# The attention context through DRAM scratch: 17 rows of a head in four transfers for 32 rows in one

## The edit

The scratch is laid out as group, head, 17 rows, tokens, and not as group, 128 rows, tokens. A store and a load are four transfers each, one for a head, of its 17 rows alone. Since 15 of each 32 rows of `cx` are then not loaded, VectorE clears `cx` once at the start of the stage, and the first load waits for that. The semaphore counts follow.

```diff
@@ -688,7 +688,7 @@
         @block.sync
         def _(sp):
             sp.dma_start(ident_f[:], ident_d).then_inc(ident_in, 16)
-            sp.sem_inc(ctx_out, 16)
+            sp.sem_inc(ctx_out, 16 * GROUP)
 
 
             sp.sem_inc(v_in[0], 32)
@@ -713,7 +713,9 @@
 
             def store(b, g, n, it):
                 hold(sp, passed, o_copied, n * TILES + it + 2)
-                sp.dma_start(ctx_d[g, :, bass.ds(b * TOKENS + it * TILE, TILE)], ctx_sb[:]).then_inc(ctx_out, 16)
+                for h in range(GROUP):
+                    sp.dma_start(ctx_d[g, h, :, bass.ds(b * TOKENS + it * TILE, TILE)],
+                                 ctx_sb[32 * h:32 * h + VW, :]).then_inc(ctx_out, 16)
 
             def body(b, g, n, left):
 
@@ -730,7 +732,7 @@
                 store(b, g, n, TILES - 1)
 
             groups(sp, lambda: shift_load(0, 0), body)
-            sp.wait_ge(ctx_out, 16 * GROUPS * BATCH * TILES + 16)
+            sp.wait_ge(ctx_out, 16 * GROUP * (GROUPS * BATCH * TILES + 1))
 
         @block.tensor
         def _(pe):
@@ -838,7 +840,7 @@
 
             def context(n, it):
                 act.wait_ge(pv_done, n * STEPS + ((it + 1) * CHUNKS + PB))
-                act.wait_ge(ctx_out, n * (16 * TILES) + (it * 16 + 16))
+                act.wait_ge(ctx_out, n * (16 * GROUP * TILES) + (it + 1) * 16 * GROUP)
                 nc.scalar.copy(ctx_sb[:], o_ps[:, 0:TILE]).then_inc(o_copied, 1)
 
             def body(b, g, n, left):
@@ -984,6 +986,7 @@
         w_turned, w_copied = sem("f_w_turned"), sem("f_w_copied")
         ready = sem("f_ready")
         var_done, rstd_steps, sd_done = sem("f_var_done"), sem("f_rstd_steps"), sem("f_sd_done")
+        cx_cleared = sem("f_cx_cleared")
         cx_in = [sem(f"f_cx_in{p}") for p in range(2)]
         h_in = [sem(f"f_h_in{p}") for p in range(2)]
         out_done = [sem(f"f_out{p}") for p in range(2)]
@@ -1032,21 +1035,27 @@
                     if from_unit(u, 2):
                         sp.wait_ge(S["c_ready"], u - 1)
                         sp.sem_inc(passed, 1)
-                    sp.dma_start(cx[:, p, :, :], ctx_d[:, :, bass.ds(u * TILE, TILE)].rearrange("g r t -> r g t")).then_inc(cx_in[p], 16)
+                    for h in range(GROUP):
+                        sp.dma_start(cx[32 * h:32 * h + VW, p, :, :],
+                                     ctx_d[:, h, :, bass.ds(u * TILE, TILE)].rearrange("g r t -> r g t")).then_inc(cx_in[p], 16)
 
                 def constants():
                     for dst, src in ((aw1, io["aw1"]), (aw2, io["aw2"]), (aa1, io["aa1"]), (aa2, io["aa2"]), (w1, io["w1"]), (w2, io["w2"]),
                                      (b1, io["b1"]), (s2r, io["aw2r"]), (b2r, io["b2r"])):
                         sp.dma_start(dst[:], src).then_inc(consts_in, 16)
 
-                units(sp, lambda: sp.dma_start(ident[:], ident_d).then_inc(ident_in, 16), load, third=constants)
+                def first():
+                    sp.dma_start(ident[:], ident_d).then_inc(ident_in, 16)
+                    sp.wait_ge(cx_cleared, 1)
+
+                units(sp, first, load, third=constants)
 
             @block.tensor
             def _(pe):
                 pe.wait_ge(ident_in, 16)
 
                 def body(u, p):
-                    pe.wait_ge(cx_in[p], (u - p) // 2 * 16 + 16)
+                    pe.wait_ge(cx_in[p], (u - p) // 2 * (16 * GROUP) + 16 * GROUP)
                     if from_unit(u, 2):
                         pe.wait_ge(S["att_done"], u - 1)
                     for s in range(SUBS):
@@ -1132,7 +1141,12 @@
                         context(u + 1, 1 - p)
                     statistics(u, p)
 
-                units(dve, lambda: context(0, 0), body, scales, whole_weights)
+                def first():
+
+                    nc.vector.memset(cx[:], 0.0).then_inc(cx_cleared, 1)
+                    context(0, 0)
+
+                units(dve, first, body, scales, whole_weights)
 
                 dve.wait_ge(S["kept"], UNITS)
                 nc.vector.tensor_scalar(var, var, EPS, None, ALU.add).then_inc(var_done, 1)
@@ -1370,7 +1384,7 @@
     v_d = nc.dram_tensor("v_scratch", [ALL, HEADS * VW], FP32).ap()
     g_d = nc.dram_tensor("g_scratch", [3, DEG * HEADS, TOKENS], BF16).ap()
     kb_d = nc.dram_tensor("kb_scratch", [32, TOKENS], BF16).ap()
-    ctx_d = nc.dram_tensor("ctx_scratch", [GROUPS, 128, ALL], FP32).ap()
+    ctx_d = nc.dram_tensor("ctx_scratch", [GROUPS, GROUP, VW, ALL], FP32).ap()
     with ExitStack() as shared:
 
         A, B = ([shared.enter_context(nc.sbuf_tensor(f"{n}{g}", [128, PAIRS, SETS, PADDED], BF16)) for g in range(2)] for n in "AB")
```

## What the kernel has to compute

```python
h = L0_tok_ref(x, W, b)                     # patches to tokens, + positions
h = h + L0_attn_ref(layernorm(h), ...)      # softmax(q k^T / 4 + Chebyshev bias) v, 12 heads
h = h + L0_ffn_ref(layernorm(h), ...)       # 192 -> 768 -> 192, quantised to integers, GELU
```

## Where the time went without the edit

| what | us |
|---|---|
| median of three runs (lowest, highest) | 5844.01 (5836.37, 5850.09) |
| the profiled execution: its own time | 5835.33 |
| the profiled execution: its span | 5833.6 |
| TensorE busy | 5564.2 (95%) |
| VectorE busy | 5053.3 (87%) |
| ScalarE busy | 4035.8 (69%) |
| last context copy of attention begins | 5434.32 |
| last store to the scratch issued | 5434.94 |
| first transpose of the context begins | 5444.9 |
| last transpose of the context begins | 5550.3 |

### One profiled run, no edit

How to read it: one execution, slowest core, us unless ns; L and a number is a source line. 1 busy time by engine, 2 the same in 40 slices (tenths; PEclk the granted TensorE clock), 3 DMA queues, 4 the chain that set the end, 5 groups by cost and what they waited for, 6 DMA issues and landing times. The chain is left out here.

```text
span 5833.6 us, 130713 instructions
## 1 busy us (share of the span) xinstructions
PE 5564.2 (95%) x44912; PEld 2258.2 (39%) x44912; DVE 5053.3 (87%) x9694; ACT 4035.8 (69%) x4877; POOL 195.3 (3%) x151
## 2 busy tenths in 40 slices
PE   8899999999999999999999999999999999999566
PEld 5333323444444344444443444444443333311344
DVE  4677789999999999999999999999999999600588
ACT  3111117878778778787787887878878878899377
POOL 2000000000000000000000000000000000000321
PEclk9555559999999999999999999999999999999878
DMA  6531232030030020300301203003021000000611
GB/s 169 118 88 61 64 65 34 6 44 7 7 44 7 8 44 6 44 7 7 44 7 21 30 7 46 5 7 45 5 34 18 4 7 6 6 6 6 202 38 40
DMA packets 193553, 205.97 MB, mean 35 GB/s; under 512 B 57250, under 2 KB 171365, under 8 KB 192869
## 3 DMA queue, kind: packets, MB, share of 16 engines
q1 hardware_dynamic: 189352, 188.15, 15.4%
q10 hardware_dynamic: 3584, 9.64, 0.6%
HBM read 117.87 MB, written 79.23 MB: 34 GB/s over the span
## 5 line engine op out<-in xcount | busy, mean ns | idle before, releaser
L851 ACT ACTIVATE P<-st_ps 128x896 f32<-128x896 f32 x4200 | 3623.5, 915 | 908.3 <-PE st_ps L757 905.1
L877 DVE TENSOR_REDUCE tile_max<-s_ps 128x1 f32<-128x512 f32 (+1 forms) x7700 | 4124.7, 615 | 71.9 <-PE s_ps L752 69.6
L757 PE MATMUL st_ps<-A,B 64*128 64x448 bf16 x16800 | 2115.3, 350 | 18.1 <-issue 2.4
L766 PE MATMUL o_ps<-P,V 128*17 128x448 f32 x16800 | 1988.4, 545 | 4.4 <-ACT P L851 4.4
L752 PE MATMUL s_ps<-B,A 63*128 63x512 bf16 (+1 forms) x7700 | 1652.6, 358 | 36.4 <-DVE tile_max L877 24.5
L757 PEld LDWEIGHTS st_ps<-A,B 64*128 64x128 bf16 x16800 | 1079.3, 94 | 485.7 <-ACT P L851 285.2
L752 PEld LDWEIGHTS s_ps<-B,A 63*128 63x128 bf16 x7700 | 547.7, 93 | 1674.2 <-DVE tile_max L877 1468.4
L471 DVE TENSOR_REDUCE tile_max<-s_ps 128x1 f32<-128x448 f32 x700 | 404.1, 619 | 193.8 <-PE s_ps L339 191.3
L766 PEld LDWEIGHTS o_ps<-P,V 128*17 128x17 f32 x16800 | 278.1, 95 | 666.3 <-issue 649.7
L1111 DVE RECIPROCAL rec<-c_ps 112x48 f32<-112x48 f32 x28 | 12.4, 444 | 408.9 <-PE c_ps L1054 407.9
L533 ACT CAST parts<-qk_ps 128x448 bf16<-128x448 f32 x84 | 44.7, 532 | 336.3 <-PE qk_ps L362 336.3
(11 more groups left out here) (122 smaller groups left out, 1703.4 us busy)
## 6 DMA issues: line engine op xcount, KB each, us to landing
qk_scratch<-parts SPq DMA_DIRECT2D x84, 336.0 KB, 2.2
A<-qk_scratch SPq DMA_DIRECT2D x288, 98.0 KB, 6.6
B<-qk_scratch SPq DMA_DIRECT2D x288, 98.0 KB, 7.4
ctx_scratch<-ctx_sb SPq DMA_DIRECT2D x84, 224.0 KB, 2.0
cx<-ctx_scratch SPq DMA_DIRECT2D x28, 672.0 KB, 5.2
v_scratch<-v_sb SPq DMA_DIRECT2D x28, 357.0 KB, 4.1
V<-v_scratch SPq DMA_DIRECT2D x12, 816.0 KB, 14.2
pe_sb<-in_pe SPq DMA_DIRECT2D x28, 336.0 KB, 4.7
```

Source lines behind the costliest of these rows:

```text
L757: return nc.tensor.matmul(st_ps[:, r, e, 0:TILE], B[g][at, r, s, k * CHUNK:(k + 1) * CHUNK], A[g][at, r, s, it * TILE:(it + 1) * TILE], st ...
L766: mm = nc.tensor.matmul(o_ps[32 * h:32 * h + VW, 0:TILE], V[g][:, k, h, :], P[:, (g + step) % PB, h // 2, h % 2, :], start=(k == 0), stop= ...
L851: nc.scalar.activation(P[:, (g + step) % PB, r, :, :], st_ps[:, r, :, 0:TILE], ACT.Exp).then_inc(p_done, 1)
L877: nc.vector.reduce_max(tile_max[:, e, r, k, m:m + 1], s_ps[:, bank(g, place(t)), 0:width], axis=AX.X).then_inc(s_read, 1)
```

## Timing with the edit

Change in run time: +6.0%.

The kernel with the change takes 6196.56 us (median of four runs, 6191.77 to 6198.0) against 5843.23 us: a ratio of 1.0603, 95% interval 1.0585 to 1.0622, 353 us slower. The span of the profiled execution grew by 362.6 us, from 5833.6 to 6196.2 us.

A forecast was written before the change was run, and what follows sets the result against it. Transfers were taken to bound the 115 us stage that reads the context back. Its +339 us, the last store's +17 and the memset's 2.3 brought the sum to about 6,203 us; predicted 6,205 us, range 6,110 to 6,300.

The forecast's parts named there:

- one engine carries a transfer of 17 rows: Context store and loads: only as many DMA engines serve a transfer as divide its rows evenly, so one for all four.
- The stage's term: Stage reading the context back, first of the FFN: 454 us against 115 us, +339 us.
- Lowering the 78 ns of the last store's packet to 70 for overlap: Price of a packet on one engine: 78 ns from the last store, taken as 70 ns since times overlap.
- the 1.4 us: Stage reading the context back: the residual load's share on the one engine, some 1.4 us a tile.
- The last store: Last store ahead of the FFN: 272 packets on one engine take 19 us and are exposed, +17 us.
- The clearing of `cx`: Start of the stage reading the context back: the memset of 2,688 elements adds 2.3 us.
- Attention: Stores during attention: 19 us each fit into a tile's 58 us, so no time is added.
- The rival forecast of an end not slower: Context stage: rows spread nearly evenly, tile about 0.4 us shorter, kernel near 5,836 us; faster 0.06, within 0.2% 0.09.

## Afterwards

### Why the prediction was right on the time, and which step of it missed

The main cause is that 17 rows cannot be divided among the 16 DMA engines, and all four transfers of a tile are then carried by one of them. A tile of the context, which took 3.8 us, takes 16.17 us, and the stage that reads the context back grows from 103.5 to 441.6 us between the first tile and the last: 338 of the 362.6 us by which the profiled execution grew (353 us by the medians). What shows it is that the time follows the divisors of the row count and not the bytes or the number of transfers: with everything else kept, 17 rows took 6196.56 us, 18 rows (nine engines) 5858.72 us, 19 rows (one) 6254.64 us, 25 rows (five) 5902.23 us. With 17 rows moved as 16 and 1, twice the transfers and the same bytes, it was 5899.82 us.

The trace does not name the engine of a packet, but it keeps the start, duration and size of each, and these tell how many packets of the context were under way at once. In the steady part with 17 rows, 380 us in the middle of the stage, their times add up to 379 us: one was under way for 90% of the time, never more than two, though four transfers of a tile were issued one behind the other. So these four do not run side by side on four engines. With 19 rows it was one as well; the commonest number, times without any left aside, was nine with 18 rows, five with 25 rows and sixteen in the kernel before. The price of a packet says the same: 79 ns with 17 rows and with 19, close to the 78 ns for which a packet of the last store occupied its engine in the kernel before. The Trainium skill, "DMA: Bandwidth & Descriptors", section "Why a DMA increments its semaphore by 16 and not by 1", says that a transfer runs on the largest number of engines, up to 16, that divides the slowest dimension (of a size other than 1) of both sides; the four row counts agree with it.

Point by point:

- That one engine carries a transfer of 17 rows was forecast from an earlier stretch of the trace before, at the start of attention, where bias loads of four and five rows were said to leave 4.6 of 16 engines busy. It held, but that stretch shows less than was read from it. By its packets, 1.1 of the 4.6 are the bias loads' and 3.3 those of the values load; in the 5 us ahead of it four bias packets were under way for 88% of the time. And four rows go to four engines too if rows are dealt one to an engine, by which 17 rows would have used all 16. That it is even division was shown by the runs, by 25 rows on five engines above all.
- The stage's term was forecast as +339 us, from a tile of 15.7 us: 204 packets at 70 ns on one engine, and 1.4 us beside them for the residual load. The stage gained 350 us: 338.1 between the tiles and 12.5 ahead of the first, in which the 2.3 us of the clearing lie too. That the tile came near 16.17 us is in part two misses that nearly cancel. Lowering the 78 ns of the last store's packet to 70 for overlap was not borne out, as a packet took 79 ns: 204 of them are 16.1 us. And the 1.4 us, for which no row was given, does not stand in the tile: 24 packets more, from 17 rows to 19, lengthened it by 1.94 us, 81 ns each, which leaves nothing over that does not grow with the rows. The residual load ran beside the context. Its packets were taken to be of 768 bytes, but the trace has 112 of 3,072 bytes for a tile.
- The last store was forecast as +17 us, from 272 packets on one engine. This step was wrong: a store carries one group, four heads of 17 rows, 68 packets and not 272. Measured was +5.4 us, from 2.35 to 7.72 us up to the next phase. The error of about 12 us nearly cancels the 9 us by which the stage and the clearing were forecast too short, so the sum's closeness to the time (6,205 against 6196.56 us) is partly luck.
- The clearing of `cx`, 2,688 elements a partition, was forecast at 2.3 us from a memset of 1,632 elements that took 1.418 us, and took 2.298 us.
- Attention was forecast not to feel the stores, 19 us each in a tile of 58 us. It did not: 4487 us from its first context copy to its last, before and after. The tile is 54 us (4487 us over 83 tiles), and the store has a quarter of the packets assumed, so there was more room than was argued.
- The rival forecast of an end not slower had the rows dealt nearly evenly to the engines and a kernel near 5,836 us. That was not what happened with 17 rows. Where the rows do divide among nine engines, with 18, the kernel came to 5858.72 us, 0.31% slower than before although it moves 216 packets a tile for 384: its tile took 4.62 us against 3.8 us. Halving the bytes could not halve the work of an engine here, as 216 packets on nine engines are 24 on each, and so are 384 on sixteen. Why the tile is longer than before is open: a packet of the context took 119 ns on average in its steady part against 90, and four issues for a tile and transposes at a lower granted clock (0.64 in the steady part, 0.88 before) stand in it too. Which of them makes it was not tried.

### What to carry to other kernels

Before cutting a transfer to the rows that are needed, look at how its row count divides: dropping 15 padding rows of 32 halved the bytes and made the load four times slower, and one unneeded row more (18 for 17) took 338 us off again. A stage that waits for transfers while the DMA share is low (0.13 here) points at transfers confined to few engines; change the row count by one and see. Count the packets that fall on one engine, and not the bytes: 24 of 18 rows on nine engines are no fewer than 24 of 128 rows on sixteen. Splitting 17 rows into 16 and 1 avoids the one engine, but eight issues then set the tile at 5.97 us. And count the packets of each transfer from its own shape: the load here has three groups, the store one.

### What the runs showed of the hardware that was not expected

- An issue on the sync engine is not of a fixed length. An issue of the load of `cx` took 279 ns at the median with 18 rows of a head, and 3747 ns with 17, where a tile's four issues together come to about the tile's 16 us. So a long issue goes here with transfers that are moved slowly, and is not a price of the issue itself. It also held up what stands behind it on the sync engine: with 17 rows the loads of constants were issued from 23 us into the FFN phase on, with 18 rows from 6 us on.
- On one engine the context moved at 204 x 1,792 bytes in 16.17 us, 22.6 GB/s, and 17 and 19 rows gave the same price per packet to 0.2%, though the residual load ran beside both.
- With a tile to transpose every 16.17 us in place of every 3.8 us, TensorE was granted less: the clock averaged 0.53 in the steady part of the changed stage against 0.88 in that of the kernel before, between its two levels of 0.5 and 1.0 (1.2 and 2.4 GHz), and a transpose took 421 ns at the median against 273. It cost nothing here, as the wait for the load was longer. The stretch of the kernel before (start:end, length, busy of TensorE, its weight loads, VectorE, ScalarE and GpSimd, clock, DMA share, GB/s):

```profile
5465.00:5545.00 80.00, 39.91 (x259) 33.86 (x260) 62.32 (x222) 4.34 (x22) 39.79 (x22) 0.88 0.88 273
```
